# Constants split in two, casting pieces and copies rescheduled in a fused attention and expert layer

### Which function is being tuned?

```python
xn = _layernorm(x, axis=-1)
# attention, one head of width 2048
qkv = jnp.einsum('bsh,oh->bso', hidden_states, w_qkv) + b_qkv      # hidden_states = xn
q, k, v = jnp.split(qkv, 3, axis=-1)
scores = jnp.einsum('bqh,bkh->bqk', q, k) / scaling
probs = jax.nn.softmax(scores, axis=-1)
context = jnp.einsum('bqk,bkh->bqh', probs, v)
out = jnp.einsum('bsh,oh->bso', context, w_out) + b_out
# experts: 8, the best 2 of each token, F = 1024, and one shared expert
h = _rmsnorm(xn, rms_weight)
topv, topi = jax.lax.top_k(softmax(ht @ router_w), 2)              # ht = h as tokens x 2048
moe = sum over the two experts of topv / sum(topv) * (silu(ht @ w_gate) * (ht @ w_up)) @ w_down
sh = jax.nn.silu(ht @ sw_gate) * (ht @ sw_up) @ sw_down
x = x + out + moe + sh
```

### What does the change do?

- At the start SyncE loads only the query and key biases, with 16 neighbouring elements for each partition (before: one element every 128), under a semaphore of its own; w_q and w_k are loaded with the same order of rows, so that the contraction pairs the same rows. VectorE waits for these two only. The value bias, b_out, the RMS weight and the router come in between the loads of token tiles 2 to 5, and VectorE uses them after block 10.
- The 16 casting pieces: six go to blocks 20 to 30 (the second product), four stay in W' (33, 35, 37, 41), none is in V, and six go to shared tiles 1, 3, 5, 7, 9, 11. Before, six were in W', three in V and seven in the shared tiles.
- x^T is copied out to DRAM in W' (before: in V, all four parts at once, behind the second load of wT).
- The chunks of expert 0 are fetched at shared tiles 2, 4, 8 and 12 (before: all four behind block 63).
- The tokens of the first three shared tiles are loaded in W' (before: behind the loads of V). The folded bias is stored ahead of the first load of wT, which no longer waits for that store to land.

```diff
--- before.py
+++ after.py
@@ -30,8 +30,9 @@
 SB0 = 16512
 OFF = 65536.0
 NBK = 64
-STAGE_B = (33, 35, 37, 39, 41, 43, 53, 55, 57)
-STAGE_I = (2, 4, 6, 7, 8, 10, 12)
+STAGE_B = (20, 22, 24, 26, 28, 30, 33, 35, 37, 41)
+STAGE_I = (1, 3, 5, 7, 9, 11)
+FIRST_I = (2, 4, 8, 12)
 LN_OF = {b: [b - 3] for b in range(3, 17)} | {17: [14, 15]}
 EV = [b % 2 if b < 18 else b % 3 for b in range(NBK)]
 
@@ -114,6 +115,7 @@
         s_st = [S(f"block_out{i}") for i in range(3)]
         s_tmm = S("tiny_mm")
         s_tiny = S("tiny_evac")
+        s_cq = S("qk_bias_in")
         s_cst = S("consts_in")
         s_wrow = S("wrow_in")
         s_kf = S("kf_in")
@@ -342,6 +344,7 @@
                                              bcolb[:, 16 + k:17 + k], start=(k == 0), stop=(k == 15))
                     last.then_inc(s_tmm, 1)
                 elif b == 12:
+                    te.wait_ge(s_bb, 2)
                     for c in range(16):
                         for k in range(16):
                             te.matmul(tiny(c, c + 1),
@@ -522,16 +525,21 @@
 
         @block.vector
         def _(ve):
-            ve.wait_ge(s_cst, 10 * 16)
-            ve.tensor_copy(bcolb[:, :], bcol[:, :])
+            ve.wait_ge(s_cq, 2 * 16)
+            ve.tensor_copy(bcolb[:, 0:32], bcol[:, 0:32])
             ve.tensor_mul(bqk[:, :], bcol[:, 0:16], bcol[:, 16:32])
             ve.drain()
             ve.reduce_sum(bqs[:, :], bqk[:, :], axis=AX.X)
             ve.drain()
             ve.tensor_copy(bqsb[:, :], bqs[:, :])
-            ve.tensor_tensor(v3(wr9, 16)[:, :, 0:8], v3(wrf, 16),
-                             wfm[:, :].unsqueeze(2).broadcast_to([128, 16, 8]), op=ALU.mult)
             ve.drain().then_inc(s_bb, 1)
+
+            def late_constants():
+                ve.wait_ge(s_cst, 8 * 16)
+                ve.tensor_copy(bcolb[:, 32:48], bcol[:, 32:48])
+                ve.tensor_tensor(v3(wr9, 16)[:, :, 0:8], v3(wrf, 16),
+                                 wfm[:, :].unsqueeze(2).broadcast_to([128, 16, 8]), op=ALU.mult)
+                ve.drain().then_inc(s_bb, 1)
 
             def ln_stats(t):
                 ve.wait_ge(s_x[t % 2], 16 * (t // 2 + 1))
@@ -744,6 +752,8 @@
                     for t in LN_OF[b][1:]:
                         ln_stats(t)
                         ln_scale(t)
+                if b == 10:
+                    late_constants()
                 if b == 29:
                     top_two()
                 elif b == 30:
@@ -969,14 +979,15 @@
         def _(gp):
             def load_r(n, k0, k1, sem):
                 gp.dma_start(out=v3(wk[n], 16)[:, k0:k1, :],
-                             in_=i_wqkv[D + k0 * 128:D + k1 * 128, n * 512:(n + 1) * 512]
-                             .rearrange("(k p) c -> p k c", p=128)).then_inc(sem, 16)
+                             in_=i_wqkv[D:2 * D, n * 512:(n + 1) * 512]
+                             .rearrange("(p k) c -> p k c", p=128)[:, k0:k1, :]).then_inc(sem, 16)
 
             def load_q(q, u, k0, k1, sem):
-                base = 0 if q < 4 else 2 * D
-                gp.dma_start(out=v3(lu[q % 2], 16)[:, k0:k1, :],
-                             in_=i_wqkv[base + k0 * 128:base + k1 * 128, u * 512:(u + 1) * 512]
-                             .rearrange("(k p) c -> p k c", p=128)).then_inc(sem, 16)
+                if q < 4:
+                    src = i_wqkv[0:D, u * 512:(u + 1) * 512].rearrange("(p k) c -> p k c", p=128)
+                else:
+                    src = i_wqkv[2 * D:3 * D, u * 512:(u + 1) * 512].rearrange("(k p) c -> p k c", p=128)
+                gp.dma_start(out=v3(lu[q % 2], 16)[:, k0:k1, :], in_=src[:, k0:k1, :]).then_inc(sem, 16)
 
             def load_wout(t):
                 if t >= 4:
@@ -1053,9 +1064,6 @@
                     load_down(0)
             gp.wait_ge(s_mm, 4 * NBK)
             load_down(1)
-            gp.wait_ge(s_xs, 16 * 4)
-            for c in range(4):
-                load_gu(c, 0, i_wg[0, :, :], i_wu[0, :, :], s_e0[c])
 
             def gather(i):
                 gp.indirect_dma_start(out=rows[i % 2][:, :], out_offset=None, in_=d_htp,
@@ -1081,6 +1089,10 @@
                 if i in STAGE_I:
                     stage_piece(*pieces[nst])
                     nst += 1
+                if i in FIRST_I:
+                    c = FIRST_I.index(i)
+                    gp.wait_ge(s_xs, 16 * 4)
+                    load_gu(c, 0, i_wg[0, :, :], i_wu[0, :, :], s_e0[c])
                 if i == 11:
                     gp.wait_ge(s_six, 16)
                     gp.wait_ge(s_tab, 1)
@@ -1134,12 +1146,9 @@
 
         @block.sync
         def _(sp):
-            for k in range(3):
+            for k in range(2):
                 sp.dma_start(out=bcol[:, 16 * k:16 * k + 16],
-                             in_=i_bqkv[k * D:(k + 1) * D].rearrange("(c p) -> p c", p=128)).then_inc(s_cst, 16)
-            sp.dma_start(out=boc[:, :], in_=i_bout.rearrange("(c p) -> p c", p=128)).then_inc(s_cst, 16)
-            sp.dma_start(out=wfm[:, :], in_=i_rmsw.rearrange("(c p) -> p c", p=128)).then_inc(s_cst, 16)
-            sp.dma_start(out=v3(wrf, 16), in_=i_router.rearrange("(c p) e -> p c e", p=128)).then_inc(s_cst, 16)
+                             in_=i_bqkv[k * D:(k + 1) * D].rearrange("(p c) -> p c", p=128)).then_inc(s_cq, 16)
             sp.dma_start(out=tri[:, :], in_=c_tri).then_inc(s_cst, 16)
             sp.dma_start(out=one[:, :], in_=c_one).then_inc(s_cst, 16)
             sp.dma_start(out=tok[:, :], in_=c_tok).then_inc(s_cst, 16)
@@ -1159,6 +1168,16 @@
                 if t >= 2:
                     sp.wait_ge(s_ht, t - 1)
                 sp.dma_start(out=xch[t % 2][:, :], in_=i_x[t * 128:(t + 1) * 128, :]).then_inc(s_x[t % 2], 16)
+                if t == 2:
+                    sp.dma_start(out=bcol[:, 32:48], in_=i_bqkv[2 * D:3 * D].rearrange("(c p) -> p c", p=128)
+                                 ).then_inc(s_cst, 16)
+                elif t == 3:
+                    sp.dma_start(out=boc[:, :], in_=i_bout.rearrange("(c p) -> p c", p=128)).then_inc(s_cst, 16)
+                elif t == 4:
+                    sp.dma_start(out=wfm[:, :], in_=i_rmsw.rearrange("(c p) -> p c", p=128)).then_inc(s_cst, 16)
+                elif t == 5:
+                    sp.dma_start(out=v3(wrf, 16), in_=i_router.rearrange("(c p) e -> p c e", p=128)
+                                 ).then_inc(s_cst, 16)
                 if t >= 1:
                     ln_out(t - 1)
             ln_out(15)
@@ -1169,20 +1188,6 @@
                     sp.wait_ge(s_mm, 4 * 16)
                 sp.dma_start_transpose(v3(woT[t // 4], 16)[:, :, (t % 4) * 128:(t % 4 + 1) * 128],
                                        wor[t % 4][:, :]).then_inc(s_WO[t % 4], 16)
-            sp.wait_ge(s_tiny, 8)
-            sp.dma_start(out=d_bo.rearrange("(c p) -> p c", p=128), in_=bos[:, :]).then_inc(s_bo, 16)
-            sp.wait_ge(s_bo, 16)
-            sp.wait_ge(s_tab, 1)
-            sp.dma_start(out=bia[:, :], in_=d_bo.partition_broadcast(128)).then_inc(s_bi, 16)
-            for n in range(4):
-                sp.wait_ge(s_mm, 16 * (11 + n))
-                for b in range(32 + n, 48, 4):
-                    sp.wait_ge(s_st[EV[b]], st_need(b))
-                sp.dma_start(out=wT[n % 2][:, :], in_=d_W[n, :, :, :].rearrange("p k c -> p (k c)")
-                             ).then_inc(s_WV[n % 2], 16)
-                if n == 1:
-                    for c in range(4):
-                        sp.dma_start(out=d_xT[c, :, :], in_=xT[c][:, :]).then_inc(s_xs, 16)
 
             def load_tok(i):
                 g = i - TL - 1
@@ -1204,7 +1209,24 @@
             for j in range(4):
                 sp.wait_ge(s_WO[j], 16 * 4)
             sp.wait_ge(s_ho, 16 * NT)
-            for i in range(TS):
+            for i in range(3):
+                load_tok(i)
+            for c in range(4):
+                sp.wait_ge(s_mm, 4 * (36 + 2 * c))
+                sp.dma_start(out=d_xT[c, :, :], in_=xT[c][:, :]).then_inc(s_xs, 16)
+            sp.wait_ge(s_tiny, 8)
+            sp.dma_start(out=d_bo.rearrange("(c p) -> p c", p=128), in_=bos[:, :]).then_inc(s_bo, 16)
+            for n in range(4):
+                sp.wait_ge(s_mm, 16 * (11 + n))
+                for b in range(32 + n, 48, 4):
+                    sp.wait_ge(s_st[EV[b]], st_need(b))
+                sp.dma_start(out=wT[n % 2][:, :], in_=d_W[n, :, :, :].rearrange("p k c -> p (k c)")
+                             ).then_inc(s_WV[n % 2], 16)
+                if n == 0:
+                    sp.wait_ge(s_bo, 16)
+                    sp.wait_ge(s_tab, 1)
+                    sp.dma_start(out=bia[:, :], in_=d_bo.partition_broadcast(128)).then_inc(s_bi, 16)
+            for i in range(3, TS):
                 load_tok(i)
             load_tok(TL + 1)
             load_tok(TL + 2)
```

### What does the profiler show before the change?

One profiled execution on the slowest core, in us unless ns is written; L12 is line 12 of the kernel. 1 busy time (PEld: TensorE's weight loads), 2 busy tenths in 40 slices (PEclk: granted clock), 3 DMA queues, 4 the chain that ended last, 5 costly groups with the idle time before them and its releaser, 6 DMA issues.

```text
span 2935.5 us, 37836 instructions; the slowest of 8 cores (2902.7 to 2935.5 us)
## 1 busy us (share of the span) xinstructions
PE 2619.8 (89%) x13515; PEld 1215.9 (41%) x13515; DVE 659.6 (22%) x1082; ACT 372.8 (13%) x424; POOL 557.4 (19%) x556
## 2 busy tenths in 40 slices
PE   5699999599669999499999889998899997999999
PEld 1244444244324444244444344444444443444444
DVE  0235410113001221021211111111111211454455
ACT  0144510000000000000011111111111111000000
POOL 1000000002110000000024344444444441110110
PEclk8799999899779999699999999999999998999999
DMA  9697899979989778889757886776887328877876
GB/s 128 134 222 191 222 164 114 137 124 123 89 139 228 156 111 148 124 120 127 134 134 149 196 204 145 181 159 160 209 208 148 130 80 277 253 221 224 243 216 208
DMA packets 339513, 490.21 MB, mean 167 GB/s; under 512 B 222592, under 2 KB 263696, under 8 KB 319632
## 3 DMA queue, kind: packets, MB, share of 16 engines
q0 software_dynamic: 130384, 243.08, 45.1%
q1 hardware_dynamic: 161824, 128.31, 24.8%
q10 hardware_dynamic: 47136, 116.41, 13.2%
HBM read 1763.57 MB, written 158.38 MB: 655 GB/s over the span
## 4 chain that ended last, share of the span: by engine, by line
PE 65%; DMA 19%; another core or an unknown queue 7%; SPq 6%; issue 1%; POOL 1%; ACT 0%; DVE 0%; ACTq 0%; DVEq 0%; POOLq 0%
PE psA L439 20%; PE psA L376 10%; PE psB L376 10%; PE psB L473 9%; PE psB L511 8%; PE psA L497 7%; DMA gc<-w_gate,gidx 7%; DMA gc<-w_up,gidx 4%; SPq L1170 3%; DMA ysh_d<-yb 3%; DMA woT<-wor 2%; DMA dn<-wd_d,didx 1%; DMA wor<-w_out 1%; DMA wT<-W_d 1%
## 5 line engine op out<-in xcount | busy, mean ns | idle before, releaser
L439 PE MATMUL psA<-gc,tokT 128*128 (+1 forms) x3520 | 807.4, 387 | 111.0 <-DMA gc<-w_gate,gidx 48.9
L439 PEld LDWEIGHTS psA<-gc,tokT 128*128 128x128 bf16 x3520 | 347.3, 99 | 540.1 <-issue 162.7
L473 PE MATMUL psB<-dn,hT 128*128 128x512 bf16 x1760 | 390.8, 380 | 8.4 <-DMA dn<-wd_d,didx 8.4
L767 DVE TENSOR_TENSOR hb<-sil,psA 128x512 bf16<-128x512 bf16 x110 | 70.7, 683 | 889.6 <-PE psA L439 889.6
L473 PEld LDWEIGHTS psB<-dn,hT 128*128 128x128 bf16 x1760 | 172.5, 98 | 217.9 <-issue 11.4
L497 PE MATMUL psA<-xT,tokT 128*128 128x512 bf16 x1024 | 227.8, 384 | 7.3 <-DMA xT<-xT_d 7.3
L511 PE MATMUL psB<-vv,PT 128*128 128x512 bf16 x1024 | 223.5, 379 | 0.0
L775 DVE COPY yb<-psB 128x512 f32<-128x512 f32 x220 | 151.5, 691 | 249.2 <-PE psB L473 195.6
L930 ACT ACTIVATE sil<-psA 128x512 bf16<-128x512 f32 x110 | 59.7, 594 | 1144.0 <-PE psA L439 1074.0
L1067 POOL DMA_INDIRECT gc<-w_gate,gidx x152 | 150.3, 989 | 205.9 <-PE psA L439 174.4
L1067 POOL DMA_INDIRECT gc<-w_up,gidx x152 | 150.3, 989 | 180.4 <-PE psA L439 152.0
(11 more groups left out here) (161 smaller groups left out, 1620.4 us busy)
## 6 DMA issues: line engine op xcount, KB each, us to landing
y_d<-yb ACTq DMA_DIRECT2D x78, 512.0 KB
wd_d<-w_down POOLq DMA_DIRECT2D x16, 2048.0 KB, 40.6
xch<-x SPq DMA_DIRECT2D x16, 1024.0 KB, 7.2
ysh_d<-yb ACTq DMA_DIRECT2D x32, 512.0 KB
pre<-x SPq DMA_DIRECT2D x16, 1024.0 KB, 6.7
ysh<-ysh_d SPq DMA_DIRECT2D x16, 1024.0 KB, 7.9
out<-pre ACTq DMA_DIRECT2D x64, 256.0 KB, 9.5
lu<-w_qkv POOLq DMA_DIRECT2D x7, 2048.0 KB, 40.9
```

The costliest lines, as they stand in the source:

```text
L439: last = te.matmul(bank(psA, 2 * part + n), tokT[i % 3][:, k * 128:(k + 1) * 128], w, start=(k == 0), stop=(k == 15))
L473: last = te.matmul(bank(psB, c), hT[i % 2][:, k * 128:(k + 1) * 128], dn[:, o:o + 512], start=(k == 0), stop=(k == 7))
L767: ve.tensor_mul(hb[i % 2][:, n * 512:(n + 1) * 512], sil[:, n * 512:(n + 1) * 512], bank(psA, 2 + n)).then_inc(s_h, 1)
```

### How fast was the old version?

| | us |
|---|---|
| median of 3 runs | 2954.01 |
| the runs | 2934.40, 2963.59, 2954.01 |
| profiled execution, its own time | 2937.1 |
| its span (slowest core, 0) | 2935.5 |
| spans of the 8 cores | 2902.7 to 2935.5 |
| TensorE busy | 2619.8 |
| VectorE / ScalarE / GpSimd busy | 659.6 / 372.8 / 557.4 |

### Did it help?

Slower: a run takes 4.5% more time than it did.

| | us |
|---|---|
| changed kernel, three runs | 3066.21, 3084.84, 3100.33 |
| kernel before, three runs | 2934.40, 2954.01, 2963.59 |
| ratio | 1.0451, 95% interval 1.0326 to 1.0577 |
| profiled execution of the changed kernel, its own time / its span | 3100.33 / 3098.7 (slowest core, 4) |

The change makes the kernel 4.5% slower. One further run of each kernel, 3339.58 and 3299.65 us, is left out; in the former the cores of one die show a granted clock of 0.82 to 0.83. TensorE was busy for 2620.6 us against 2619.8 before, on the slowest core of each profiled execution, so the 163 us between the two spans are waits and not slower matmuls.

What follows compares the result with a forecast made beforehand. TensorE was taken to set the end almost everywhere, busy 2620 of 2936 us, so only its waits could move. Terms -30 -35 -34 -8 +10 +65 = -32 us gave about 2920 us, range 2870 to 2985.

Steps and rivals of the forecast that it cites:

- the gains of 97 us: Waits won at the start (30), V (35), shared tile 3 (34) and W' last quarter (8), less 10 us for scattered loads.
- The loss before W': Four casting pieces enter GpSimd's queue ahead of lu for W', costing 44 to 88 us, taken as 65.
- Start, 30 us forecast: With only two small contiguous constant loads in front, the third block waits for its weights alone: 30 us won.
- The scattered constants at tiles 2 to 5: Four scattered loads return between these token tiles, at up to 16 us each against blocks of 13.8: 10 us lost.
- V, 35 us forecast: Fourth product V, without the wait for the scattered bias store and the x^T copy beside it: 35 of 40.5 us won.
- Last quarter of W', 8 us forecast: One casting piece less stands ahead of lu, but the x^T copy now competes: 8 of 27 us won.
- Shared tile 3, 34 us forecast: Tokens ready sooner and no burst of expert loads at 1114 us: 34 of the 44 us wait won.
- The forecast's strongest way to the other side: Each piece costs 40 us, W' starts 130 us late by four pieces, scattered constants stall the blocks: 3000 us.

### Why was the prediction wrong?

The forecast was about 2920 us, 1% faster than 2954. It summed 30, 35, 34 and 8 us won at the start, in V, at shared tile 3 and in W' against 65 us lost before W' and 10 at the start. Measured was a ratio of 1.0451, some 133 us slower. Two of its steps failed: the gains of 97 us did not come, and the casting pieces cost more than 65.

**The main cause of the outcome is the new places of the casting pieces, above all of the four queued beside blocks 20 to 26, among the w_out loads.** With all pieces alone put back, the changed kernel took 1.009 times the time before (interval 1.001 to 1.017) instead of 1.045; with the pieces alone moved in the kernel before it took 1.028 times (1.022 to 1.034); with those four alone moved on into V, the changed kernel took 1.020 times (1.013 to 1.028). In the stage from block 16 to block 32 the new places add 72 us to the changed kernel (349.6 against 277.9) and 81 to the kernel before (334.5 against 253.9), by medians of the cores.

**The loss before W': the mechanism was named, part of it left out.** The forecast took 11 us for 2 MB alone, about twice that beside transposes, and 65 us for the four pieces ahead of lu, the slices of w_v that W' starts on. For this stage that was not far off the 72 to 81 us. But the pieces cost the kernel some 106 us (an estimate: 1.045 less 1.009, of 2954), and the forecast had nothing for the rest: with the pieces at their new places W' took 16 us longer (313.3 against 297.1) and the shared tiles 18 (387.1 against 368.7).

Nor is it only the order in GpSimd's queue. The pieces slow the w_out transposes themselves: SyncE's sixteen took 298 us instead of 234 in the changed kernel, and 271 instead of 207 in the kernel before, 64 us more in both pairs (medians of the cores). Each load of w_out waits for a buffer that such a transpose frees, and lu stands behind the last of these loads. TensorE's wait before W' is one for lu, which came 62 us later into the queue than before and then took 58 us to land instead of 31.5 (medians). On the profiled core block 32 began at 686.5 us, 0.7 behind the landing of lu, while the last transpose was still being issued. In the chain that ended last the transposes stand one behind the other (start us, us, what), with no wait for a w_out load between them:

```profile
400.80 43.01 SPq L1189
443.81 0.05 issue
443.85 0.02 SPq L1186
443.87 0.03 issue
443.90 40.30 SPq L1189
484.20 0.05 issue
484.25 0.02 SPq L1186
484.26 0.03 issue
484.29 21.82 SPq L1189
```

The rows of the transfer queues show what they shared: the transposes' queue, q1, and GpSimd's, q0, from 340 us to the start of W' (packets, MB, share of 16 engines), first of the kernel before, then of the changed one.

```profile
DMA  9653999999999999999999999999999999999999
q1 hardware_dynamic: 36142, 11.47, 59.9%
q0 software_dynamic: 4675, 10.80, 31.4%
```

```profile
DMA  7999999999999999999999999999999999999999
q1 hardware_dynamic: 31948, 8.66, 54.9%
q0 software_dynamic: 13390, 19.66, 50.9%
```

Already before the change the engines show no free slice there but at the beginning. 8.9 MB more went through q0, most of it casting pieces, and the stretch grew from 246 to 346 us. A packet of q1 took 65 ns before and 95 after (an estimate: share times stretch times 16, over the packets), and one transpose took 39.5 us to land in the median where it had taken 24.3. The Trainium skill says in "DMA: Bandwidth & Descriptors", Queues, rings and completion order, that each transfer engine goes round between the queues that it has work for, packet by packet. By that rule two queues share an engine although different engines issue them, and the slower transposes agree with it; the turns themselves are not in the trace. With lu issued ahead of most of the pieces the wait only moved to block 35 (56.5 us on w_out), and the way from block 16 to V stayed as long as it was (661 us against 663).

**The gains were waits, not work, and most of them only moved.** With the pieces back, what remains of the change should have won 97 us and wins nothing (ratio 1.009; 1.005 with the x^T copy back in V as well). This is the larger of the two misses: of the 165 us between the forecast and the measured time it makes some 124, the pieces some 41 (estimates from the same ratios).

- Start, 30 us forecast: block 3 began 18 us sooner (medians; 8 to 16 in the five other kernels with the same start), because wk, the slices of w_k, and not the constants then ended the wait (21.8 us before block 1, 4.5 before block 3). And it was lost again: with the pieces moved, W' started at 649 us with the new start and at 645 with the old one.
- The scattered constants at tiles 2 to 5, 10 us lost by the forecast, which carried over the 15.4 to 16.4 us for which three of them held SyncE's queue at the very start: no cost seen, 0.5 to 1.0 us of SyncE each, and the blocks up to 16 took 200 us against 195.
- V, 35 us forecast: all of its 40.5 us of waits went. But the x^T copy put into W' lengthened W' by 33 us (313.3 against 280.2 with the copy back in V), where V gained 21 by it (226.2 against 247.4).
- Last quarter of W', 8 us forecast: the wait fell from 23.2 us to none, but at the second quarter it rose from none to 38.1 and at the third from none to 71.1, both on lu. The forecast had no term for these two.
- Shared tile 3, 34 us forecast: the wait of 44.0 for tokens is gone, and the way from tile 0 to the middle of tile 15 took 387 us instead of 375. The waits view of the shared tiles (us in total, times, longest) shows what came instead, first before, then after:

```profile
DVE yb L775 <- DMA ysh_d<-yb: 53.6, 8, 14.4
PE psA L439 <- DMA tokT<-htp_d: 44.0, 1, 44.0
```

```profile
DVE yb L785 <- DMA ysh_d<-yb: 110.3, 9, 28.1
PE psB L390 <- DVE yb L785: 46.9, 5, 13.7
```

VectorE waited twice as long for the stores of the shared expert's results, and TensorE 46.9 us for VectorE (9.1 before). Expert 0's loads and six casting pieces now stand between these tiles (DMA share 0.91 before, 0.96 after, by stretch). With the pieces alone moved the same way took 361 us, with the rest of the change alone 369, and with both 387. That the transfers of the two crowd each other there is a reading of these numbers and was not tested by itself.

The forecast's strongest way to the other side, 3000 us by pieces at 40 us each and a start of W' 130 us late, had the direction. W' started 82 us late by the medians and 100 on the profiled core, but the gains that were to stand against it were not there.

With both the pieces and the x^T copy put back, the stages of the trace look shorter than before (W' 272.5 us against 296.0) while the time is no shorter. This is largely the execution that stands for the kernel before in that comparison: its median core took 2916 us, and that of the six runs of the kernel before on the experiments' chip 2876 to 2903, beside 2890 and 2921 with both put back. So differences of some 20 us against that execution show nothing.

### What carries over to other kernels?

Before work is moved into a stretch, read the transfer engines' row there, and not only the issuing queue's: here they were full, the next stage of TensorE waited for a transfer, and every piece put in moved that stage by 18 to 20 us (an estimate: 72 to 81 us over the four pieces ahead of lu). Follow also what the slowed transfers hold up, as the transposes here held the w_out loads and these held lu. Count a removed wait as a gain only after looking for the transfer that will end the next one. When a view names a releaser, check in the program that the instruction waits for it at all, and that it landed just before. The room was in V after the change (DMA share 0.45): four casting pieces put there made V 8 us longer (234.6 against 226.2) and let W' start 85 us sooner, though that kernel was still 2.0% slower than the one before.

### What did the runs show of the hardware that was not expected?

- A w_out transpose of 512 KB, issued by SyncE, held its queue for 13.7 us in the mean with w_out loads beside it (218.5 / 16) and 21.3 us with casting pieces beside it as well (341.6 / 16). The transposes of the normalized token tiles, of the same size but spaced out, landed in 7.1 us in the median, and the engines were not idle there either: DMA share 0.85 from 120 to 350 us, against 1.20 in the stretch of the w_out transposes (the share adds up the packets' times, so it can pass 1).
- The scattered load of b_out (2048 single elements) held SyncE's queue for 15.4 us at the very start, amid the weight loads, and for 0.96 us at 143 us. The hold is not the load's own alone: `tri`, 32 KB and not scattered, stood behind three such loads and held the queue for 16.6 us before the change, and for 0.42 us after it, with only the two bias loads in front.
- TensorE stood idle for 13.2 us, put down to "issue", amid the small matmuls of the router (`L358`) in the changed kernel, where it had 1.7 before. It was 12.0 and 16.2 in two others and 1.3 to 5.9 in the remaining four. It does not go with the pieces: it was 12.0 with pieces and x^T copy put back, and 3.3 with the pieces alone moved. The profile names no cause for it.
